# A ring of twelve tiles for the rounded exponentials, and four waits a head pair for GpSimd in an eight-core attention block

## The chip, the cores and the metric

One Trainium2 chip, all eight cores. Each core computes one of the eight images of the batch; nothing passes between cores. The metric is the device time in microseconds of the slowest core, from one launch. In the text TensorE multiplies matrices (in the profile PE, its weight loads PEld), VectorE is DVE, ScalarE is ACT, GpSimd is POOL, and SyncE (SP) issues the DMAs.

## The reference

For each image x of 1024 positions with 768 channels the reference computes x + attention(groupnorm(x)):

```
g   = (x - mean) / sqrt(var + 1e-5)          # over 32 groups of 24 channels and all positions
qkv = g @ qkv_w + qkv_b                      # 768 -> 3 x 12 heads x 64
q,k = t * cos + rot_half(t) * sin            # rotary, for q and k
att = softmax(q k^T / 8) @ v                 # 12 heads, 1024 x 1024 scores each
out = x + att @ proj_w + proj_b
```

All of it is in float32.

## The kernel before

Operands of TensorE are float32 values that were rounded to a shorter form (`f32r`). To keep the accuracy, nearly every operand is split into a rounded high part and a low part, the difference: `w_hi`, `w_lo` for weights, `xn_hi`, `xn_lo` for the normalised input, `k_hi` and the low part of k (written back into `raw_k`), `p_hi` and `p_lo` for the exponentials. A product is made of three or two matmuls.

The work goes by pairs of heads, 0 to 5 (`PAIRS`). A pair has four units: head 0 or 1, queries 0 to 511 or 512 to 1023. A unit has eight tiles of 128 keys by 512 queries, so a pair has 32 tiles (`TILES`), and every engine's program is a loop over pairs and over i = 0 to 31. For each tile:

- TensorE (`scores`, lines 1071 and 1072) makes scores two tiles ahead into one of three banks `st`;
- ScalarE (`exps`, lines 623 and 624) writes the rounded exponential `p_hi` and the full one back into `st`, two tiles ahead;
- VectorE (`p_low`, line 816) subtracts: `p_lo` = `st` - `p_hi`, also two tiles ahead;
- TensorE (`values`, lines 1084 and 1090) multiplies both with v into `u1` and `u2`;
- GpSimd (`add_up`, lines 532 and 537) adds the `p_hi` tiles two at a time into `acc`: at odd i it adds tiles i+1 and i+2, for all but the first of each unit, and after the last couple sums `acc` into `acc_sum` (line 545). ScalarE rounds that to `sum_hi` one tile into the next unit (`split_sum`, line 689, in tiles 1, 9, 17 and 25), GpSimd subtracts (`sum_lo`, line 550), and TensorE multiplies both with ones for the softmax's denominator (lines 1124, 1125).

`p_hi` has eight tiles, one for each k of a unit. `exps` of tile n therefore waits for the product of tile n-8 (`pv_done`) and for GpSimd's addition of it (`acc_done`).

Beside its own attention each pair prepares the next one, in an order written out by hand: X_PLAN says after how many tiles TensorE makes which projections into the bank `bx`; `evacuate` (line 637) copies them out; SPLIT_W = {5: "k", 13: "v", 28: "q"} says in which tile ScalarE rounds weights (line 603) and VectorE makes their low parts (`split_w`, line 805); SyncE makes the rotated copy of q and k by DMA (`rotate`, line 357); ROPE has GpSimd multiply with cos and sin (lines 517, 518), for k in tile 14; ROPE_ADD has VectorE add the two (line 822), for k in tile 19; in tile 20 ScalarE rounds k (`round_qk`, line 648) and VectorE makes its low part (`qk_lo`, line 826), and SyncE spreads both by DMA to the operand tiles. Y_PLAN spreads the maxima of the scores (TensorE line 1114, VectorE line 837) over two banks `by`; eight maxima of 512 queries give `neg_m` (line 844), which TensorE turns into a row (line 1120) that ScalarE copies into `qb` (line 661). The eight for the next pair's first unit are made in tiles 25 to 28, two in each, and the row in tile 29.

At the end of a unit ScalarE copies `u1` (line 679), VectorE makes `t` (line 849) and `att` (line 851). GpSimd multiplies `att` with the reciprocals (`normalise`, line 561) in tiles 22 and 31. In the last pair nothing is prepared; instead the output projection's weights are split (GpSimd, line 583), `att` is split (VectorE, line 868), and the first part of the output projection is made.

Each engine works through its own list in order. Engines meet only through semaphores that count up: `wlo_done` counts low parts of weights, `add_done["k"]` VectorE's adds of k, `qklo_done["k"]` low parts of k. The order of weights is W_ORDER, and SyncE's `load_w` of the next weights waits for `wlo_done` of those before, as there is one buffer `w_raw`.

The lists of tile i, in order, where the change touches them: GpSimd has `split_sum` (if i % 8 is 1), a wait in the last pair, `add_up`, `rope`, `normalise`. VectorE has `unit_sum`, the maxima, `p_low` of tile i+2, `split_next`, `rope_add`, `qk_lo`. ScalarE has `unit_out`, `exps` of tile i+2, the rows, `split_sum` (if i % 8 is 1), `evacuate`, `round_qk`, `split_next`.

## Time and profile before

| what | value |
|---|---|
| three runs, median (lowest to highest) | 520.9 us (520.32 to 522.25) |
| the profiled execution's own time | 521.43 us |
| its span, slowest core (core 4) | 519.7 us |
| spans of the eight cores | 516.9 to 519.7 us |
| busy TensorE / VectorE / GpSimd / ScalarE | 484.4 / 415.8 / 360.7 / 349.1 us |
| mean granted TensorE clock of the cores | 0.987 to 0.993 |
| matmuls / VectorE / ScalarE / GpSimd instructions | 2104 / 625 / 606 / 273 |

The page describes one execution on its slowest core. A row of a timeline has the start from the span's beginning and the duration in us, engine, line, operation, output<-inputs, shapes, how many instructions of the same kind follow each other without a gap (x2), and in brackets the idle time ahead of it and what ended that. An instruction's duration includes time in which it is held up by another engine. Pairs begin, by the first product with `p_lo` of each, at 67.0, 132.8, 202.2, 272.7, 342.8 and 412.0 us.

### The profile page before, as it was taken

The page shows a single profiled execution, that of the slowest core. Times are in us where ns is not written, and L with a number is a line of the kernel's source. Part 1 is how long each engine was busy: PE and PEld are TensorE (multiplying, and loading weights), DVE is VectorE, ACT ScalarE, POOL GpSimd, SP SyncE. Part 2 cuts the span into 40 slices and gives each one's busy share as a digit, 9 for nine tenths or more (in the row PEclk, how much of TensorE's full clock was granted, in tenths as well). Part 3 has the DMA queues.
Part 4 walks back from the last instruction along what each step waited for, and adds up shares of the span by engine and source line. Part 5 has one row for each costly group of instructions (what it writes and reads, how often), then busy time and mean ns, then how long its engine had stood idle before and what let it go on. Part 6 is the DMA issues. An engine that isn't in the chain of part 4 may idle for free.

```text
span 519.7 us, 7063 instructions; the slowest of 8 cores (516.9 to 519.7 us)
## 1 busy us (share of the span) xinstructions
PE 484.4 (93%) x2104; PEld 375.9 (72%) x2104; DVE 415.8 (80%) x625; ACT 349.1 (67%) x606; POOL 360.7 (69%) x273
## 2 busy tenths in 40 slices
PE   0899999989999999999999999999999887999997
PEld 0588577766887778887778777788777565878785
DVE  4675679989789989779888798988798798674765
ACT  0433468878778787877788687878678976454630
POOL 6000049987759999598998599995989987535510
PEclk9999999999999999999999999999999968999999
DMA  8726620330622426215324226062136544100006
GB/s 205 209 67 166 153 72 31 82 82 21 153 72 71 107 58 132 72 42 132 63 61 113 72 77 138 21 153 68 46 81 185 111 114 179 63 1 1 21 12 242
DMA packets 24229, 48.72 MB, mean 94 GB/s; under 512 B 9344, under 2 KB 9344, under 8 KB 24192
## 3 DMA queue, kind: packets, MB, share of 16 engines
q1 hardware_dynamic: 24192, 48.28, 36.1%
q8 instruction: 17, 0.28, 0.2%
q14 instruction: 20, 0.16, 0.1%
HBM read 19.80 MB, written 3.19 MB: 44 GB/s over the span
## 4 chain that ended last, share of the span: by engine, by line
PE 57%; DVE 19%; issue 10%; ACT 8%; DMA 3%; SPq 1%; POOL 1%; ACTq 0%; DVEq 0%; POOLq 0%
PE bx L1009 13%; DVE maxes L837 7%; PE bx L1027 7%; PE u L1090 5%; PE by L1114 5%; PE u L1084 5%; PE st L1072 5%; PE st L1071 5%; DVE p_lo L816 4%; PE st L1009 3%; DMA att<-xT 2%; ACT st L624 2%; DVE raw_k L822 2%; PE by L1120 2%; PE st L1027 2%
## 5 line engine op out<-in xcount | busy, mean ns | idle before, releaser
L623 ACT ACTIVATE p_hi<-st 128x512 fp32r<-128x512 f32 x192 | 114.9, 599 | 81.5 <-PE st L1072 79.5
L816 DVE TENSOR_TENSOR p_lo<-st,p_hi 128x512 fp32r<-128x512 f32 x192 | 130.5, 683 | 22.4 <-ACT st L624 21.6
L837 DVE TENSOR_REDUCE maxes<-by 128x1 f32<-128x512 f32 x192 | 124.6, 682 | 23.4 <-PE by L1114 23.2
L537 POOL TENSOR_TENSOR acc<-acc,p_hi 128x512 f32<-128x512 f32 x92 | 127.3, 1405 | 21.1 <-ACT p_hi L623 15.1
L624 ACT ACTIVATE st<-st 128x512 f32<-128x512 f32 x192 | 114.3, 595 | 0.0
L532 POOL TENSOR_TENSOR acc<-p_hi 128x512 f32<-128x512 f32 x46 | 63.0, 1392 | 48.8 <-ACT p_hi L623 47.6
L1090 PE MATMUL u<-p_lo,vs 128*128 128x512 f32 x192 | 78.5, 409 | 4.2 <-DVE p_lo L816 2.6
L1084 PE MATMUL u<-p_hi,vs 128*128 128x512 f32 x192 | 78.6, 409 | 1.5 <-issue 1.4
L1071 PE MATMUL st<-qa,ka 128*128 128x512 f32 x192 | 76.7, 400 | 0.8 <-ACT qb L661 0.8
L1072 PE MATMUL st<-qb,kb 128*128 128x512 f32 x192 | 76.5, 398 | 0.0
L1114 PE MATMUL by<-ka,qa 128*128 128x512 f32 x184 | 65.2, 410 | 4.1 <-DVE maxes L837 3.6
L1009 PE MATMUL bx<-xn_hi,w_hi 128*128 128x512 f32 x174 | 68.4, 393 | 0.2 <-DVE w_lo L805 0.2
L1009 PE MATMUL bx<-xn_hi,w_lo 128*128 128x512 f32 x174 | 68.2, 392 | 0.0
L1009 PE MATMUL bx<-xn_lo,w_hi 128*128 128x512 f32 x174 | 68.2, 392 | 0.0
L1090 PEld LDWEIGHTS u<-p_lo,vs 128*128 128x128 f32 x192 | 37.0, 193 | 16.9 <-DVE p_lo L816 5.7
L1114 PEld LDWEIGHTS by<-ka,qa 128*128 128x128 f32 x184 | 35.2, 191 | 19.3 <-DVE maxes L837 11.3
L550 POOL TENSOR_TENSOR sum_lo<-acc_sum,sum_hi 128x512 fp32r<-128x512 f32 x23 | 31.1, 1352 | 20.4 <-ACT sum_hi L689 20.0
L1084 PEld LDWEIGHTS u<-p_hi,vs 128*128 128x128 f32 x192 | 36.8, 191 | 10.1 <-issue 3.4
L1072 PEld LDWEIGHTS st<-qb,kb 128*128 128x128 f32 x192 | 36.9, 192 | 8.5
L1071 PEld LDWEIGHTS st<-qa,ka 128*128 128x128 f32 x192 | 36.8, 191 | 8.4 <-issue 0.9
L1009 PEld LDWEIGHTS bx<-xn_hi,w_hi 128*128 128x128 f32 x174 | 32.7, 188 | 8.5 <-issue 0.6
L1009 PEld LDWEIGHTS bx<-xn_hi,w_lo 128*128 128x128 f32 x174 | 32.7, 188 | 7.0
(215 smaller groups left out, 804.9 us busy)
## 6 DMA issues: line engine op xcount, KB each, us to landing
w_raw<-wqkv SPq DMA_DIRECT2D x16, 384.0 KB, 3.3
ka<-k_hi SPq DMA_DIRECT2D x24, 256.0 KB, 4.3
att<-xT SPq DMA_DIRECT2D x6, 512.0 KB, 10.0
rot<-raw_q SPq DMA_DIRECT2D x48, 64.0 KB, 2.0
qa<-q_hi SPq DMA_DIRECT2D x12, 256.0 KB, 3.0
qb<-q_hi SPq DMA_DIRECT2D x12, 256.0 KB, 3.7
qa<-raw_q SPq DMA_DIRECT2D x12, 256.0 KB, 4.3
kb<-raw_k SPq DMA_DIRECT2D x12, 256.0 KB, 4.4
```

The lines of the kernel that those rows point to most:

```text
L532: m = g.tensor_tensor(acc[:, j], p_hi[:, j], p_hi[:, 2 + j], ALU.add)
L537: m = g.tensor_tensor(acc[:, j], acc[:, j], p_hi[:, 2 * r + j], ALU.add)
L623: a.activation(p_hi[:, k], st[:, n % ST], ACT.Exp, scale=SCALE).then_inc(hi_done, 1)
L624: a.activation(st[:, n % ST], st[:, n % ST], ACT.Exp, scale=SCALE).then_inc(exp_done, 1)
L816: v.tensor_tensor(p_lo[:, n % (KT // 2)], st[:, n % ST], p_hi[:, i % KT], ALU.subtract).then_inc(lo_done, 1)
L837: v.tensor_reduce(maxes[:, i // 2, i % 2:i % 2 + 1], by[:, bank], AX.X, ALU.max, negate=True).then_inc(y_free[bank], 1)
L1009: return t_.matmul(bank, wt[:, t * P:t * P + P], xt[:, t * N + half * Q:t * N + half * Q + Q], start=i == 0, stop=i == PROD - 1)
L1071: t_.matmul(st[:, n % ST], ka[h][:, key], qa[h][:, qs], start=True, stop=False)
L1072: t_.matmul(st[:, n % ST], kb[h][:, key], qb[h][:, qs], start=False, stop=True).then_inc(st_done, 1)
L1084: t_.matmul(u1[:], vs[h][:, k, 0:2 * D], p_hi[:, k], start=k == 0, stop=k == KT - 1)
L1090: t_.matmul(u2[:], vs[h][:, k, D:3 * D], p_lo[:, n % (KT // 2)], start=k == 0, stop=k == KT - 1).then_inc(pv_done, 1)
L1114: m = t_.matmul(by[:, bank], queries[:, qt * P:qt * P + P], keys[:, kh * Q:kh * Q + Q], start=True, stop=True)
```

## The change

`p_hi` becomes a ring of twelve tiles, over which the 192 tiles of the kernel run on without regard to units; `exps`, `add_up`, `p_low` and `values` take the tile's place from its number in the whole kernel. In `exps` the two waits are for the tile twelve back. GpSimd gets four waits, for each pair that prepares a next one: in tile 5 for the low part of k's weights (VectorE makes it in tile 5), ahead of `add_up`; in tile 17, ahead of `split_sum`, for both of VectorE's adds of k (made in tile 19), and behind `split_sum`, ahead of `add_up`, for the low part of k (made in tile 20); in tile 29 for the low part of q's weights (made in tile 28), ahead of `add_up`. The space for descriptors of GpSimd's DMAs is set to 1024 bytes; GpSimd issues none.

```diff
--- before.py
+++ after.py
@@ -176,6 +176,8 @@
 
 POOL_SETUP, DVE_SETUP = 8, 6
 
+RING = 12
+
 WARM_TILE, WARM_UP = CT - 2, (8, 2, 8)
 
 
@@ -221,7 +223,7 @@
         kb = [sb(f"kb{h}", [P, N], f32r) for h in range(2)]
         SET = {"q": 3 * 16, "k": 2 * 16}
         vs = [sb(f"vs{h}", [P, KT, 3 * D], f32r) for h in range(2)]
-        p_hi, p_lo = sb("p_hi", [P, KT, Q], f32r), sb("p_lo", [P, KT // 2, Q], f32r)
+        p_hi, p_lo = sb("p_hi", [P, RING, Q], f32r), sb("p_lo", [P, KT // 2, Q], f32r)
         acc, acc_sum, sum_hi = sb("acc", [P, 2, Q]), sb("acc_sum", [P, Q]), sb("sum_hi", [P, Q], f32r)
         sum_lo = sb("sum_lo", [P, Q], f32r)
 
@@ -520,6 +522,10 @@
             def add_up(p, i):
 
                 unit, r = p * UNITS + i // KT, i % KT // 2
+
+                def tile(k):
+                    return p_hi[:, (unit * KT + k) % RING]
+
                 if r == 0:
                     return
 
@@ -529,12 +535,12 @@
 
                         pool.wait_ge(fold_done, unit)
                     for j in range(2):
-                        m = g.tensor_tensor(acc[:, j], p_hi[:, j], p_hi[:, 2 + j], ALU.add)
+                        m = g.tensor_tensor(acc[:, j], tile(j), tile(2 + j), ALU.add)
                     m.then_inc(acc_done, 1)
                 else:
                     pool.wait_ge(acc_done, unit * 3 + r - 1)
                     for j in range(2):
-                        m = g.tensor_tensor(acc[:, j], acc[:, j], p_hi[:, 2 * r + j], ALU.add)
+                        m = g.tensor_tensor(acc[:, j], acc[:, j], tile(2 * r + j), ALU.add)
                     m.then_inc(acc_done, 1)
                 if r == 3:
                     pool.wait_ge(acc_done, unit * 3 + 3)
@@ -570,8 +576,20 @@
             for p in range(PAIRS):
                 e, nxt = p + 1, p < LAST
                 for i in range(TILES):
+                    if nxt and i == 17:
+
+                        pool.wait_ge(add_done["k"], HALVES * (e + 1))
                     if i % KT == 1 and p * UNITS + i // KT:
                         split_sum(p * UNITS + i // KT - 1)
+                    if nxt and i == 5:
+
+                        pool.wait_ge(wlo_done, W_AT["k", e] + 1)
+                    if nxt and i == 17:
+
+                        pool.wait_ge(qklo_done["k"], e + 1)
+                    if e + 1 < PAIRS and i == 29:
+
+                        pool.wait_ge(wlo_done, W_AT["q", e + 1] + 1)
                     if p == LAST and i in GIVE_WAY:
 
                         pool.wait_ge(attlo_done, 2 * GIVE_WAY[i])
@@ -614,13 +632,14 @@
                 split_w(o, e, w_raw[:], w_hi[:, W_BUF[o] * C:W_BUF[o] * C + C])
 
             def exps(p, i):
-                unit, k, n = p * UNITS + i // KT, i % KT, p * TILES + i
+                n = p * TILES + i
                 act.wait_ge(st_done, n + 1)
-                if n >= KT:
-
-                    act.wait_ge(pv_done, n - KT + 1)
-                    act.wait_ge(acc_done, (unit - 1) * 3 + max(k // 2, 1))
-                a.activation(p_hi[:, k], st[:, n % ST], ACT.Exp, scale=SCALE).then_inc(hi_done, 1)
+                if n >= RING:
+
+                    unit, k = divmod(n - RING, KT)
+                    act.wait_ge(pv_done, n - RING + 1)
+                    act.wait_ge(acc_done, unit * 3 + max(k // 2, 1))
+                a.activation(p_hi[:, n % RING], st[:, n % ST], ACT.Exp, scale=SCALE).then_inc(hi_done, 1)
                 a.activation(st[:, n % ST], st[:, n % ST], ACT.Exp, scale=SCALE).then_inc(exp_done, 1)
 
             def evacuate(o, e, half):
@@ -813,7 +832,7 @@
                 if n >= KT // 2:
 
                     dve.wait_ge(pv_done, n - KT // 2 + 1)
-                v.tensor_tensor(p_lo[:, n % (KT // 2)], st[:, n % ST], p_hi[:, i % KT], ALU.subtract).then_inc(lo_done, 1)
+                v.tensor_tensor(p_lo[:, n % (KT // 2)], st[:, n % ST], p_hi[:, n % RING], ALU.subtract).then_inc(lo_done, 1)
 
             def rope_add(e, o, half):
                 cut = slice(half * Q, half * Q + Q)
@@ -1081,7 +1100,7 @@
                     if unit:
                         pe.wait_ge(t2_done, unit)
                 pe.wait_ge(hi_done, n + 1)
-                t_.matmul(u1[:], vs[h][:, k, 0:2 * D], p_hi[:, k], start=k == 0, stop=k == KT - 1)
+                t_.matmul(u1[:], vs[h][:, k, 0:2 * D], p_hi[:, n % RING], start=k == 0, stop=k == KT - 1)
                 if k == 0 and unit:
 
                     pe.wait_ge(u_free, unit)
@@ -1093,7 +1112,7 @@
                     bank, n_before = y_bank(("sum", unit))
                     if k == 0:
                         pe.wait_ge(y_free[bank], n_before)
-                    m = t_.matmul(by[:, bank], ones[:], p_hi[:, k], start=k == 0, stop=k == KT - 1)
+                    m = t_.matmul(by[:, bank], ones[:], p_hi[:, n % RING], start=k == 0, stop=k == KT - 1)
                     if k == KT - 1:
                         m.then_inc(y_done[bank], 1)
 
@@ -1261,7 +1280,8 @@
         "wp": np.ascontiguousarray(np.asarray(L0_conv_proj_w)),
         "bp": np.ascontiguousarray(np.asarray(L0_conv_proj_b).reshape(CT, P).T),
     }
-    nc = bacc.Bacc("TRN2", target_bir_lowering=False, num_devices=CORES)
+    nc = bacc.Bacc("TRN2", target_bir_lowering=False, num_devices=CORES,
+                   dynamic_dma_scratch_size=1024)
     args = [nc.dram_tensor(n, v.shape, mybir.dt.from_np(v.dtype), kind="ExternalInput").ap()
             for n, v in [("xT", xT[0]), *shared.items()]]
     out = nc.dram_tensor("yT", [C, N], mybir.dt.float32, kind="ExternalOutput").ap()
```

## Rows read from the trace of the kernel before

**Rows 1.** The page: TensorE's busy time, and the chain that ended last by engine.
```profile
PE 484.4 (93%) x2104; PEld 375.9 (72%) x2104; DVE 415.8 (80%) x625; ACT 349.1 (67%) x606; POOL 360.7 (69%) x273
...
PE 57%; DVE 19%; issue 10%; ACT 8%; DMA 3%; SPq 1%; POOL 1%; ACTq 0%; DVEq 0%; POOLq 0%
```

**Rows 2.** The list of waits (us in total, times, longest).
```profile
PE u L1090 <- DVE p_lo L816: 2.6, 5, 0.6
```

**Rows 3.** Timeline, TensorE, pair 3, tile 23: start and duration in us, line, operation.
```profile
321.67 0.39 PE L1125 MATMUL by<-sum_lo,ones 128*128 128x512 f32 x1
...
321.90 0.40 PE L1084 MATMUL u<-p_hi,vs 128*128 128x512 f32 x1
...
322.88 0.50 PE L1090 MATMUL u<-p_lo,vs 128*128 128x512 f32 x1 [0.58 <-DVE p_lo L816]
```

**Rows 4.** Timeline, GpSimd, VectorE and ScalarE, pair 3, tiles 19 to 23.
```profile
316.45 1.73 POOL L550 TENSOR_TENSOR sum_lo<-acc_sum,sum_hi 128x512 fp32r<-128x512 f32 x1
...
318.14 3.00 POOL L532 TENSOR_TENSOR acc<-p_hi 128x512 f32<-128x512 f32 x2
...
316.21 2.52 DVE L822 TENSOR_TENSOR raw_k<-raw_k,rot 128x512 f32<-128x512 f32 x2
...
318.76 1.05 ACT L648 CAST k_hi<-raw_k 128x1024 fp32r<-128x1024 f32 x1 [0.98 <-DVE raw_k L822]
```

**Rows 5.** Single lines: duration in ns, least/median/most; first and last start.
```profile
L805 DVE SCALAR_TENSOR_TENSOR w_lo<-w_raw,rstd,w_hi x16: 1007/1514/2056, 22.2 to 373.1; 128x768 fp32r<-128x768 f32 x16
...
L826 DVE TENSOR_TENSOR raw_k<-raw_k,k_hi x6: 1217/1798/2376, 56.0 to 389.6; 128x1024 fp32r<-128x1024 f32 x6
...
L822 DVE TENSOR_TENSOR raw_k<-raw_k,rot x10: 709/1772/1815, 107.4 to 386.7; 128x512 f32<-128x512 f32 x10
...
L822 DVE TENSOR_TENSOR raw_k<-raw_k,recip_b x2: 691/692/693, 45.7 to 48.2; 128x512 f32<-128x512 f32 x2
```

**Rows 6.** Timeline, the same engines, pair 3, tiles 25 to 29.
```profile
327.37 1.29 POOL L545 TENSOR_TENSOR acc_sum<-acc 128x512 f32<-128x512 f32 x1
...
332.61 2.54 POOL L532 TENSOR_TENSOR acc<-p_hi 128x512 f32<-128x512 f32 x2
...
328.80 0.61 ACT L689 CAST sum_hi<-acc_sum 128x512 fp32r<-128x512 f32 x1
...
329.62 0.60 ACT L623 ACTIVATE p_hi<-st 128x512 fp32r<-128x512 f32 x1 [0.21 <-PE st L1072]
...
331.05 0.68 DVE L816 TENSOR_TENSOR p_lo<-st,p_hi 128x512 fp32r<-128x512 f32 x1
...
335.02 0.16 DVE L844 TENSOR_REDUCE neg_m<-maxes 128x4 fp32r<-128x8 f32 x1
```

**Rows 7.** Timeline, VectorE and ScalarE, pair 2, tiles 19 and 25.
```profile
245.62 3.52 DVE L822 TENSOR_TENSOR raw_k<-raw_k,rot 128x512 f32<-128x512 f32 x2
...
258.64 0.61 ACT L689 CAST sum_hi<-acc_sum 128x512 fp32r<-128x512 f32 x1
```

**Rows 8.** Timeline, all engines, pair 0, tiles 16 to 28.
```profile
101.96 2.28 POOL L518 TENSOR_TENSOR rot<-rot,sin 128x512 f32<-128x512 f32 x1
...
119.83 1.29 POOL L550 TENSOR_TENSOR sum_lo<-acc_sum,sum_hi 128x512 fp32r<-128x512 f32 x1 [3.53 <-ACT sum_hi L689]
...
107.39 2.83 DVE L822 TENSOR_TENSOR raw_k<-raw_k,rot 128x512 f32<-128x512 f32 x2
...
121.37 0.68 DVE L816 TENSOR_TENSOR p_lo<-st,p_hi 128x512 fp32r<-128x512 f32 x1
...
119.14 0.61 ACT L689 CAST sum_hi<-acc_sum 128x512 fp32r<-128x512 f32 x1
...
116.45 0.47 PE L1084 MATMUL u<-p_hi,vs 128*128 128x512 f32 x1 [0.88 <-issue]
```

**Rows 9.** Timeline, VectorE and GpSimd, start of pair 5.
```profile
416.94 2.55 DVE L868 TENSOR_TENSOR w_hi<-att,xn_hi 128x512 fp32r<-128x512 f32 x1
...
417.64 1.30 POOL L550 TENSOR_TENSOR sum_lo<-acc_sum,sum_hi 128x512 fp32r<-128x512 f32 x1
```

## The prediction

> **What bounds the kernel now.** I read the page first: TensorE is busy for 93% of the span, and the chain that ended last is made of TensorE for 57% and VectorE for 19%, of GpSimd for 1% [rows 1]. So a gain has to appear as a shorter TensorE stall, and the next question is which stalls VectorE causes. The list of waits has one that recurs: `u<-p_lo` (the product with the low parts) waits for `p_lo`, 2.6 us in 5 waits, longest 0.6 [rows 2]. Five is the number of head pairs that prepare a next pair, and the timeline finds the wait each time at tile 23. In pair 3 the two products of tile 23 start at 321.90 and 322.88 [rows 3], 0.98 us apart, where 0.23 is the step of matmuls that nothing disturbs (321.67 to 321.90): 0.75 us lost, 0.17 more than the idle time that the row states. Over five pairs that is 2.6 + 5 x 0.17 = 3.4 us.
>
> Why is `p_lo` of tile 23 late? The timeline of the three other engines, read backwards [rows 4]: its subtraction waited for ScalarE, whose exponentials of tile 23 came after the cast `k_hi`; the cast stood idle 0.98 us for VectorE's adds of k (`raw_k<-raw_k,rot`), two in 2.52 us from 316.21. Line by line [rows 5], the ten adds take 709 ns at the least and 1772 in the median, while the same add for the first pair, made when GpSimd does nothing, takes 692. `w_lo` takes 1007 at the least and 1514 in the median, the low part of k (`raw_k<-raw_k,k_hi`) 1217 and 1798. In [rows 4] the second add can't end before GpSimd's `sum_lo` (316.45 to 318.18) has, and GpSimd's two `acc` additions behind it take 3.00 us where a couple that nothing holds takes 2.54 [rows 6]. The two engines hold each other up when both read from SBUF; that is what the new waits are aimed at.
>
> **The change, part by part.** *The ring of twelve.* It adds no instruction. An exponential now needs the products and the GpSimd addition of the tile twelve back instead of eight. No ScalarE wait in the trace before is ended by GpSimd's additions or by `u`, so alone it is worth nothing: 0. It is the cover of the next parts: in pair 3 (pairs are counted from 0) the addition of tiles 18 and 19 will end at about 322.9 (below), and with eight tiles the exponentials of tiles 24 and 25 would stand behind it. The smaller descriptor space only makes room; all DMAs are issued by SyncE. 0.
>
> *The wait for `w_lo` of k at tile 5.* VectorE saves about 0.5 us in each of four pairs (the median of 1.51 us less the 1.01 us that it takes alone [rows 5]). No TensorE wait is near it, so I cost it at nothing; what hides it is tiles 5 to 8, in which TensorE is fed; without that cover it would be a gain of 4 x 0.5 = 2 us at most. GpSimd's addition of tiles 6 and 7 moves back by up to 3 us, and behind it the sum of unit 0, which ScalarE casts at tile 9; then GpSimd waits for a DMA (the rotated q) anyway. Cover: the gap before that DMA. SyncE's queue, which loads the next weights behind `w_lo`, moves 0.5 us forward, and its copies of k by a microsecond with the cast of k (below); no DMA is added.
>
> *The wait for `w_lo` of q at tile 29.* VectorE makes it in tile 28, GpSimd is then in the additions of tile 28, and the wait stands ahead of those of tile 30: it comes when the subtraction is over. 0, between -0.2 and +0.2 us a pair.
>
> *The two waits at tile 17.* These decide. Walk through pair 3, with what is removed and what is queued behind. GpSimd is free at 316.45, where it began `sum_lo`, and now waits for the adds. They start at 316.21 as before and, not held, take about 1.4 us (2 x 0.69): until 317.6 (before 318.73, 1.1 us later). The cast starts at 317.8 (a row has to be copied first), ends at 318.85, a microsecond earlier; tile 23's exponentials end at 319.95, long before TensorE needs them. So the 0.75 us at tile 23 are gone. Meanwhile GpSimd's `sum_lo` runs from 317.7 to 319.0, holds the low part of k until then, and that takes until 320.25 (its shortest time is 1.22 [rows 5]). Only now may GpSimd add tiles 18 and 19: from 320.3 instead of 318.14. It has seven operations to the end of the unit's sum `acc_sum`, 9.2 us when nothing holds them (three couples of 2.54, the sum 1.29, gaps of 0.3 in all): to 329.5, where it was 328.66 [rows 6]. GpSimd gives 2.6 us of waiting for 1.7 us of being held: 0.85 us late.
>
> What is late next: ScalarE casts `acc_sum` into `sum_hi` in tile 25, in order ahead of tile 28's exponentials. It did so at 328.80, 0.14 us after the sum: no slack at all [rows 6]. Now the cast is at 329.6, the exponentials begin at 330.2 instead of 329.62 (0.21 us of idle time absorb a part), tile 28's `p_lo` at 331.4 instead of 331.05, and the maxima of the next pair behind it on VectorE end about 0.1 us later than before, so that `neg_m`, whose row TensorE needs in tile 29, is at 335.1 instead of 335.02 [rows 6]. TensorE had come 0.75 us earlier and gives it all back: +0.1 us for the pair. Pairs 1 and 4 have the same pattern of starts in the timeline as pair 3, so +0.3 us for the three. Pair 2 had more room: its adds began at 245.62 and took 3.52 us; now 1.4, until 247.0; then 1.05 for the cast with 0.2 of order around it, 0.2 for the port and 1.23: additions from 249.7, sum at 258.9, and the cast, at 258.64 before, is late by 0.3 us only [rows 7]. I keep half of the 0.6 us of its stall: -0.3.
>
> Pair 0 is the odd one [rows 8]. GpSimd had nothing to normalise and was far ahead: it left `rot` at 104.24, and stood 3.53 us idle before `sum_lo` at 119.83, so its sum was ready at 116.3. Now it waits from 104.24 until the adds end at 108.75 (107.39 + 2 x 0.68), subtracts until 110.1 (1.29), VectorE makes the low part until 111.35, and the sum comes at 111.4 + 9.2 = 120.6: 4.3 us later, and 1.45 us after the time of the cast (119.14). The exponentials of tile 28 follow at 121.2, `p_lo` at 122.4 instead of 121.37. From there to `neg_m` VectorE works without a gap (two maxima and one `p_lo` a tile), so the whole microsecond arrives at TensorE: +1.0. The stalls that go earlier (0.8 us at tile 23, and about 0.4 of the 0.88 before 116.45) are given back in full with it.
>
> The last pair has no such waits, but takes GpSimd 0.85 us late. At 416.94 VectorE's `att` subtraction took 2.55 us: it was held by the GpSimd operation in flight and by `sum_lo` (417.64 to 418.94) as well [rows 9]. If both slide, up to 0.8 us; if VectorE slips in between, 0. I take the middle, +0.4. The Trainium skill (SBUF — State Buffer, "Who interferes with whom") says that the first to start gets the shared ports for its whole instruction and the other is blocked until then; by that rule VectorE would lose one instruction's rest and this term would be 0, the sum 0.4 us less. The row disagrees with it here.
>
> Sum: +1.0 + 3 x 0.1 - 0.3 + 0.4 = +1.4 us. It is made against the profiled execution: span 519.7, its own time 521.4, 0.5 us above the median of 520.9 of the three runs. On the median: 522.3 us.
>
> **The rivals.** *A, the gain stays.* VectorE's time is what counts, and the late sum does not hurt, because ScalarE can take its cast late without TensorE noticing. Then the time falls by 3.4 + 0.4 = 3.8 us: 517.1. For it: GpSimd is 1% of the chain, and in pair 2 there is slack. Against it: 0.14 us of slack at the cast in pair 3, and pair 0's 1.45 us. The Trainium skill (SBUF — State Buffer, "Summary: rules for kernel authors") advises to let that engine be the blocked one which is off the critical path; by that rule this rival would hold, if GpSimd is off it at tile 25. *B, slower.* The place is ScalarE's cast in tile 25 (and pair 5's start). If the lateness passes through undamped it costs 1.45 in pair 0, 0.85 each in pairs 1, 3 and 4, 0.3 in pair 2 and 0.8 in the last: 5.1 us, 526.0. It decides where GpSimd's sum comes more than about 0.6 us after the old cast, the sum of ScalarE's and VectorE's idle time behind it; halfway, +2.6 to +5.1, is its likely size, 524.8. *C, the waits do not keep the engines apart*: GpSimd is released between the adds and the low part, and `sum_lo` meets the latter again; `w_lo` is met before the wait. Then what is won and lost is a few tenths, 521.
>
> **How the numbers follow.** My case 0.50, A 0.24, B 0.16, C 0.10. About 0.5%, 2.6 us, is what can be told from no change. Faster by that is A nearly alone and the odd chance of mine: 0.24. Slower is most of B and a tail of mine: 0.18. The rest, 0.58, is within. The range runs from A's 517.2 to 525.0, over B's likely size; what is left out is the far side of either.
>
> **What would show it.** The adds of k and the low part of k: about 690 and 1230 to 1450 ns. The wait of `u<-p_lo` at tile 23 gone. GpSimd's `acc_sum` of unit 2 about 0.9 us later against tile 16 in pairs 1 to 4, 4 in pair 0; a new wait of ScalarE's `sum_hi` for it, and TensorE's row or `by<-ka` at tiles 27 to 29 waiting more for VectorE. If `sum_hi` never waits, or waits and TensorE still passes tile 29 earlier, I am wrong and A is right; if pairs 1 to 4 each grow by over half a microsecond, B is.

## The result: 522.7 us, 0.25% above the kernel before

The changed kernel's median is 522.72 us over 20 runs, that of the kernel before 521.58 over 20 runs on the same chips; the ratio is 1.0025 with an interval of 1.0014 to 1.0036. Here and below, medians are of all runs, and ratios leave out the runs in which the cores of one die ran for long at a lower clock. The forecast was 1.4 us more, and 1.1 us (by the medians) to 1.3 us (by the ratio) more was measured. So much for the total. Its parts did not all come as forecast, and two of them missed in opposite directions.

**The page of the changed kernel** (its profiled execution took 522.42 us; the span is that of core 1, the slowest):

```profile
span 520.7 us, 7064 instructions; the slowest of 8 cores (518.0 to 520.7 us)
...
PE 482.1 (93%) x2104; PEld 374.8 (72%) x2104; DVE 404.5 (78%) x625; ACT 348.8 (67%) x606; POOL 349.4 (67%) x273
...
PE 70%; DVE 13%; ACT 6%; issue 6%; DMA 2%; POOL 2%; SPq 0%; ACTq 0%; DVEq 0%; POOLq 0%
```

Against [rows 1], VectorE and GpSimd are each 11 us less busy: they hold each other up less. VectorE's share of the chain fell from 19% to 13%. And the kernel is not faster.

**Single lines** (duration in ns, least/median/most; then the first and last start in us):

```profile
L841 DVE TENSOR_TENSOR raw_k<-raw_k,rot x10: 679/682/820, 107.0 to 386.1; 128x512 f32<-128x512 f32 x10
```
```profile
L845 DVE TENSOR_TENSOR raw_k<-raw_k,k_hi x6: 1214/1226/1347, 55.6 to 388.1; 128x1024 fp32r<-128x1024 f32 x6
```
```profile
L824 DVE SCALAR_TENSOR_TENSOR w_lo<-w_raw,rstd,w_hi x16: 1007/1112/2080, 21.8 to 372.4; 128x768 fp32r<-128x768 f32 x16
```

These answer to [rows 5]: the adds of k fell from a median of 1772 to 682 ns, the low part of k from 1798 to 1226, the low parts of weights from 1514 to 1112. The waits do keep the engines apart where they stand; the low part of v's weights, which has none, still takes up to 2080.

**The list of waits** (us in total, times, longest):

```profile
POOL acc L543 <- DVE w_lo L824: 14.3, 5, 3.7
...
POOL sum_lo L556 <- DVE raw_k L841: 9.6, 5, 4.5
PE by L1133 <- DVE maxes L856: 8.9, 12, 2.5
ACT sum_hi L708 <- POOL acc_sum L551: 8.7, 5, 2.7
...
POOL acc L538 <- DVE raw_k L845: 6.2, 5, 1.4
```

Of `u<-p_lo` waiting for `p_lo` [rows 2] one wait of 0.7 us is left, in the last pair; none is at tile 23. In its place stands the third row, TensorE's `by<-ka` waiting for VectorE's maxima (8.9 us, before 3.6), and under it the reason: ScalarE's cast `sum_hi` waits for GpSimd's `acc_sum` in all five pairs.

**The timeline of pair 3 on core 1**, in the order of cause and effect, from tile 17 of GpSimd to tile 28 of TensorE:

```profile
315.65 1.35 DVE L841 TENSOR_TENSOR raw_k<-raw_k,rot 128x512 f32<-128x512 f32 x2
...
317.08 1.30 POOL L556 TENSOR_TENSOR sum_lo<-acc_sum,sum_hi 128x512 fp32r<-128x512 f32 x1 [1.23 <-DVE raw_k L841]
...
318.34 1.23 DVE L845 TENSOR_TENSOR raw_k<-raw_k,k_hi 128x1024 fp32r<-128x1024 f32 x1 [0.74 <-ACT k_hi L667]
...
319.64 2.55 POOL L538 TENSOR_TENSOR acc<-p_hi 128x512 f32<-128x512 f32 x2 [1.27 <-DVE raw_k L845]
...
321.35 0.40 PE L1103 MATMUL u<-p_hi,vs 128*128 128x512 f32 x1
...
321.59 0.39 PE L1109 MATMUL u<-p_lo,vs 128*128 128x512 f32 x1
...
327.63 1.30 POOL L551 TENSOR_TENSOR acc_sum<-acc 128x512 f32<-128x512 f32 x1
...
328.96 0.62 ACT L708 CAST sum_hi<-acc_sum 128x512 fp32r<-128x512 f32 x1 [1.49 <-POOL acc_sum L551]
329.49 0.59 ACT L642 ACTIVATE p_hi<-st 128x512 fp32r<-128x512 f32 x1
...
330.60 0.69 DVE L835 TENSOR_TENSOR p_lo<-st,p_hi 128x512 fp32r<-128x512 f32 x1 [0.86 <-ACT st L643]
...
331.21 0.39 PE L1091 MATMUL st<-qb,kb 128*128 128x512 f32 x1
331.94 1.09 PE L1133 MATMUL by<-ka,qa 128*128 128x512 f32 x2 [0.34 <-DVE maxes L856]
```

The same couple of products before the change (core 4):

```profile
332.61 0.40 PE L1072 MATMUL st<-qb,kb 128*128 128x512 f32 x1
332.85 0.91 PE L1114 MATMUL by<-ka,qa 128*128 128x512 f32 x2
```

The two products of tile 23 are 0.24 us apart (321.35, 321.59), where [rows 3] had 0.98: the gain is there. The cast of `acc_sum` starts 0.03 us after the sum ends and had waited 1.49 us for it, where in [rows 6] it waited for nothing. Tile 28's exponentials and `p_lo` stand behind it, the maxima behind those, and the two products of maxima at 331.94 come 0.73 us after the product at 331.21 and take 1.09 us for two instead of the 0.62 of an undisturbed couple: about 0.9 us lost, where the kernel before loses 0.2 (332.61 to 332.85, then 0.91 for the two).

**Pair by pair**, mean of the eight cores, one pair being from its first product with `p_lo` to that of the next (worked out from the two traces, each of one execution; in pair 5, to the end of its last one):

| us | up to pair 0 | 0 | 1 | 2 | 3 | 4 | 5 | rest |
|---|---|---|---|---|---|---|---|---|
| before | 66.02 | 65.89 | 69.41 | 70.00 | 69.82 | 69.32 | 86.89 | 20.65 |
| changed | 66.18 | 67.48 | 69.45 | 69.93 | 69.50 | 69.14 | 86.75 | 21.09 |
| forecast of the difference | 0 | +1.0 | +0.1 | -0.3 | +0.1 | +0.1 | +0.4 | 0 |
| measured | +0.2 | +1.6 | 0.0 | -0.1 | -0.3 | -0.2 | -0.1 | +0.4 |

Pairs differ by up to 0.4 us between kernels with the same waits (the first experiment), so in the middle pairs no single difference of the table says anything; what happens inside them is read tile by tile below.

**Pair 0.** The stall behind the late cast, core 1:

```profile
108.33 1.30 POOL L556 TENSOR_TENSOR sum_lo<-acc_sum,sum_hi 128x512 fp32r<-128x512 f32 x1 [4.53 <-DVE raw_k L841]
...
120.07 0.62 ACT L708 CAST sum_hi<-acc_sum 128x512 fp32r<-128x512 f32 x1 [2.70 <-POOL acc_sum L551]
...
123.06 1.09 PE L1133 MATMUL by<-ka,qa 128*128 128x512 f32 x2 [1.40 <-DVE maxes L856]
```

Pair 0 took 66.7 and 66.8 us on cores 1 and 4, and 67.3 to 67.9 on the six others (before: 65.8 to 66.0 on all). What sets the six apart is the clock. The windows of core 0 and then of core 4 (start:end, length, busy time and count of each engine, granted TensorE clock, DMA share, GB/s):

```profile
core 0: us, PE busy (x) PEld busy (x) DVE busy (x) ACT busy (x) POOL busy (x), PEclk, DMA share, GB/s
...
122.00:126.00 4.00, 3.50 (x10) 2.59 (x10) 3.96 (x8) 2.66 (x6) 3.86 (x4) 0.67 0.01 2
...
core 4: us, PE busy (x) PEld busy (x) DVE busy (x) ACT busy (x) POOL busy (x), PEclk, DMA share, GB/s
...
122.00:126.00 4.00, 3.16 (x14) 2.03 (x14) 3.96 (x8) 3.21 (x7) 3.86 (x4) 1.00 0.00 0
```

On core 0 the granted clock falls to its lower level, 1.2 GHz, right behind the stall of 2.1 us, for a part of this window; on core 4, with the same stall, it stays at 2.4 GHz, and so it does on core 1, where 0.6 us of the stall come two tiles earlier. So pair 0 costs 0.85 us by the late cast and, where the clock falls, 0.6 to 1.1 us more.

### The profile page after: what moved, and what is told of

Read it like the earlier page. It is cut to its first block, busy times and chain, and to the rows that moved or that the text cites. A ratio compares the mean times of both kernels' runs of the same rounds, so it can differ in the third digit from the quotient of the medians.

```text
span 520.7 us, 7064 instructions; the slowest of 8 cores (518.0 to 520.7 us)
## 1 busy us (share of the span) xinstructions
PE 482.1 (93%) x2104; PEld 374.8 (72%) x2104; DVE 404.5 (78%) x625; ACT 348.8 (67%) x606; POOL 349.4 (67%) x273
## 4 chain that ended last, share of the span: by engine, by line
PE 70%; DVE 13%; ACT 6%; issue 6%; DMA 2%; POOL 2%; SPq 0%; ACTq 0%; DVEq 0%; POOLq 0%
PE bx L1028 18%; PE bx L1046 7%; PE u L1109 7%; PE u L1103 7%; PE by L1133 6%; PE st L1091 6%; PE st L1090 6%; DVE maxes L856 5%; PE st L1028 3%; DVE p_lo L835 2%; DMA att<-xT 2%; PE by L1139 2%; PE st L1046 2%; PE u L1028 2%; ACT st L643 1%
## 5 line engine op out<-in xcount | busy, mean ns | idle before, releaser
L543 POOL TENSOR_TENSOR acc<-acc,p_hi 128x512 f32<-128x512 f32 x92 | 121.5, 1342 | 31.1 <-DVE w_lo L824 14.3
L538 POOL TENSOR_TENSOR acc<-p_hi 128x512 f32<-128x512 f32 x46 | 60.6, 1338 | 54.4 <-ACT p_hi L642 47.5
L1109 PE MATMUL u<-p_lo,vs 128*128 128x512 f32 x192 | 77.1, 402 | 2.0 <-DVE att L870 1.4
```

Source lines behind the costliest of these rows:

```text
L538: m = g.tensor_tensor(acc[:, j], tile(j), tile(2 + j), ALU.add)
L543: m = g.tensor_tensor(acc[:, j], acc[:, j], tile(2 * r + j), ALU.add)
L1109: t_.matmul(u2[:], vs[h][:, k, D:3 * D], p_lo[:, n % (KT // 2)], start=k == 0, stop=k == KT - 1).then_inc(pv_done, 1)
```

## The experiments

Every kernel was compared with the kernel before on its own chip, in five rounds where nothing else is said. Twelve ran:

| kernel | us | before | ratio (interval) |
|---|---|---|---|
| ring alone | 520.81 | 521.44 | 0.999 (0.9981 to 0.9999) |
| tile 17's waits alone | 522.65 | 521.44 | 1.0025 (1.0013 to 1.0038) |
| changed, cast in tile 26 | 518.17 | 521.44 | 0.9934 (0.9917 to 0.995) |
| before, cast in tile 26 | 521.40 | 521.44 | 0.9993 (0.9982 to 1.0004) |
| changed, pair 0 without tile 17's waits | 521.15 | 521.50 | 0.9989 (0.9978 to 1.0) |
| cast in tile 26, one more wait in tile 13 | 517.69 | 521.50 | 0.993 (0.9917 to 0.9943) |
| cast in tile 26, no wait for the low part of k | 517.56 | 521.50 | 0.9921 (0.9904 to 0.9939) |
| the last, cast back in tile 25 | 523.29 | 521.76 | 1.0028 (1.0014 to 1.0043) |
| the last but one, ring of eight | 526.98 | 521.76 | 1.0113 (1.0088 to 1.0138) |
| before, GpSimd late (3 rounds) | 535.85 | 521.50 | 1.0266 (1.0248 to 1.0285) |
| ring of twelve, GpSimd late (3 rounds) | 531.61 | 521.76 | 1.0187 (1.0157 to 1.0217) |
| the last, cast in tile 26 (3 rounds) | 528.48 | 521.76 | 1.012 (1.0086 to 1.0154) |

### Which part carries the effect

The ring with none of the four waits:

```diff
-                    if nxt and i == 17:
-                        pool.wait_ge(add_done["k"], HALVES * (e + 1))
...
-                    if nxt and i == 5:
-                        pool.wait_ge(wlo_done, W_AT["k", e] + 1)
-                    if nxt and i == 17:
-                        pool.wait_ge(qklo_done["k"], e + 1)
-                    if e + 1 < PAIRS and i == 29:
-                        pool.wait_ge(wlo_done, W_AT["q", e + 1] + 1)
```

> The ring of twelve with none of the four waits. My theory (the late unit sum gives the gain back): the ring costs and brings nothing, the time is that of the kernel before within 0.5 us, tile 23's wait of u<-p_lo is there again in five pairs (0.6 us each), ScalarE's sum_hi waits for nothing. Rival (the ring's new places of the tiles, or a later reuse, cost something themselves): 1 us or more over the kernel before, with no wait that explains it.

Ratio 0.999, and pair 0 at 65.91 us as before. The ring by itself is worth 0.6 us by the median and at most 1.0 by the interval, which only just leaves out no change.

The other way about, the two waits in tile 17 stay and the ones in tiles 5 and 29 go:

```diff
-                    if nxt and i == 5:
-                        pool.wait_ge(wlo_done, W_AT["k", e] + 1)
...
-                    if e + 1 < PAIRS and i == 29:
-                        pool.wait_ge(wlo_done, W_AT["q", e + 1] + 1)
```

> Ring and the two waits of tile 17; the waits of tiles 5 and 29 are left out. My theory: as the changed kernel, +1.3 us against before (within 0.6), as the two waits of tile 17 carry both the gain and the loss; a new stall of by<-ka at tile 28 of 0.5 us in pairs 1 to 4 and about 2 in pair 0. Rival (the waits of tiles 5 and 29 matter): it is over 1 us away from the changed kernel.

Ratio 1.0025, that of the whole change, and every pair within 0.2 us of it (pair 0: 67.42). The whole effect is in tile 17; the cost of nothing for tiles 5 and 29 stands.

### Is it ScalarE's place in line?

The forecast rests on one link: the cast `sum_hi`, in line ahead of tile 28's exponentials. If that is the link, the cast can be done one tile later, behind them, and GpSimd's lateness costs nothing while the gain at tile 23 stays. Only ScalarE's loop is touched:

```diff
-                    if i % KT == 1 and before >= 0:
+                    if (i % KT == 1 and i != 25 or nxt and i == 26 or not nxt and i == 25) and before >= 0:
                         split_sum(before)
```

> The changed kernel with one thing moved: ScalarE casts the sum of unit 2 in tile 26, behind tile 28's exponentials, and not in tile 25 ahead of them (pairs 0 to 4). My theory: the stall at tile 28 goes, and the gain at tile 23 is kept: 0.5 to 0.7 us in each of pairs 1 to 4 and 1 us or more in pair 0 against before, 3 to 4.5 us against the changed kernel, so 2 to 3.5 us faster than before. Rival (the stall at tile 28 comes from VectorE's or TensorE's own order, or from GpSimd's lateness by another way, for example sum_lo): the time stays within 1 us of the changed kernel.

> The kernel before with the cast of unit 2's sum moved to tile 26 in the same way. My theory: the cast had 0.1 us of slack but was not late, so nothing is won: within 0.5 us of before. Rival (the cast's place alone is worth something, and the waits are not needed for the gain of the run with both): 1 us or more faster than before.

With the four waits the time falls to a ratio of 0.9934, without them it stays at 0.9993. This is the clearest pair of the study: the same edit is worth 4.5 us in the one kernel (from 1.2 above before to 3.3 below it) and nothing in the other. ScalarE in pair 3 (core 0), with the cast behind two exponentials:

```profile
325.44 0.60 ACT L642 ACTIVATE p_hi<-st 128x512 fp32r<-128x512 f32 x1 [0.74 <-PE st L1091]
325.94 0.59 ACT L643 ACTIVATE st<-st 128x512 f32<-128x512 f32 x1
326.46 0.61 ACT L708 CAST sum_hi<-acc_sum 128x512 fp32r<-128x512 f32 x1
```

The exponentials wait for TensorE, as they did before the change, and the cast for nothing. TensorE's stall at tile 28 is 0.18 us in each of pairs 1 to 4, as in the kernel before, where the changed kernel has 0.87 to 0.92 (means of the eight cores, beyond the undisturbed step), and pair 0 takes 64.91 us, a microsecond less than before. Only pair 5 is 1.3 us longer; of that below.

### Pair 0

In pair 0 GpSimd was far ahead, so its two waits throw its lead away. They are left out there, with the ring and all else as changed:

```diff
-                    if nxt and i == 17:
+                    if nxt and p and i == 17:
```

(at both places)

> The changed kernel without the two waits of tile 17 in pair 0 alone. My theory: pair 0 had no gain to keep but the largest loss, so it returns to 65.9 us (from 66.7 to 67.9) and its two stretches of low clock do not occur; the time is 1.3 to 1.8 us under the changed kernel, so that of the kernel before within 0.6 us. Rival (what pair 0 loses is caught up later, or the losses of the other pairs are as large): less than 0.7 us under the changed kernel.

Pair 0 is back at 65.94 us, no core shows the fall of the clock in it, and the total is 1.5 us (by the medians) to 1.9 us (by the ratios) below the changed kernel, each taken against the kernel before on its own chips: ratio 0.9989. So pair 0 is more than the whole loss, and what is left of the change is level with before.

### How much does late GpSimd work cost?

Here GpSimd is made late without being kept apart from VectorE: two more additions (into tiles that nobody reads; no output needs them) behind tile 17's `split_sum`, in the kernel before (the space for descriptors is 1024 bytes, as in the changed kernel, to make room for those tiles):

```diff
                         split_sum(p * UNITS + i // KT - 1)
+                    if nxt and i == 17:
+                        for j in range(2):
+                            g.tensor_tensor(spare[:, j], acc[:, 0], acc[:, 1], ALU.add).then_inc(spare_done, 1)
+                        pool.wait_ge(spare_done, 2 * p + 2)
```

> The kernel before, in which GpSimd makes two additions more in tile 17, behind sum_lo, into a tile that nobody reads: it becomes 2.6 us late in pairs 0 to 4, and VectorE gains nothing. It prices the lateness alone. My theory: pair 0 has 2.8 us of slack and loses nothing; pairs 1, 3 and 4 lose about 1.6 us each by the cast in tile 25, with a stall of by<-ka at tile 28, pair 2 about 1: +5 to +7 us. Rival (ScalarE's late cast costs nothing, TensorE has enough ahead): under +1.5 us.

It came out at 1.0266, 14 us instead of 5 to 7: a miss. The list of waits says where:

```profile
ACT p_hi L629 <- POOL acc L534: 12.1, 4, 3.4
```

With eight tiles the exponentials of tiles 24 and 25 overwrite `p_hi` tiles that GpSimd has not yet added; that of tile 24 waits for it in pairs 1 to 4, up to 3.4 us. That is the other consumer, the one that the prediction had said the ring covers. Pair 0, where GpSimd has its lead, took 65.92 us: nothing.

The same additions with the ring of twelve, and then with the cast in tile 26 as well:

> The run with two further additions of GpSimd in tile 17 took 14 us more, with waits of ScalarE's exponentials for GpSimd of up to 3.4 us: the eight tiles, not the cast. Here the same additions with the ring of twelve and none of the four waits. My theory (two prices of lateness, that of the ring of eight and that of the cast in tile 25): the waits of the exponentials go, and what is left is the cast's: nothing in pair 0, 1 to 1.6 us in pairs 1 to 4 with the stall of by<-ka at tile 28, +4 to +7 us against before. Rival (the cast costs nothing by itself): under +1.5 us.

> The run before this one in the list, ring and late GpSimd, with the cast in tile 26. My theory: the stall at tile 28 goes; the lateness, 2.6 us, now meets the next place, the product of sum_lo with ones in tile 29, which had 1.8 us of slack in pairs 1, 3 and 4: +1 to +3 us against before. Rival (the lateness reaches TensorE by another way than the cast): as the run with the cast in tile 25, within 1 us.

```profile
ACT sum_hi L702 <- POOL acc_sum L553: 10.6, 4, 3.6
PE by L1127 <- DVE maxes L850: 10.4, 7, 2.4
```
```profile
PE by L1137 <- POOL sum_lo L558: 3.7, 4, 1.6
```

With the ring (first fence) no exponential waits for GpSimd, but the cast does, and TensorE's stall at tile 28 is 1.5 to 2.2 us a pair (mean of the cores, beyond the undisturbed step). The loss is 9.8 us, though, and I had expected 4 to 7. In the profiled execution (533.05 us) cores 4 to 7 have a mean granted clock of 0.974 to 0.979 and lose 12.8 us in pairs 1 to 4; cores 0 to 3, at 0.987 to 0.990, lose 7.0. The two other executions that count, at 530.1 and 530.2 us with clocks of 0.983 to 0.994, are still 8.4 us up. So the clock is a part of the miss, and the rest is not explained. With the cast a tile later (second fence) that stall is gone and the next consumer shows, the sum's two products in tile 29, which wait for `sum_lo`, at 0.5 to 1.3 us. Pairs 1 to 4 cost 2.6 us together and pair 5 1.7; the time is 6.3 us (by the ratio) to 6.7 us (by the medians) up where I had expected 1 to 3, from a few runs up to 2.8 us apart, so its size stays loose. The order of consumers is what these three show: the ring's tile, then ScalarE's cast, then TensorE's sum.

### Which of tile 17's waits is needed, and is the ring?

To the changed kernel with the cast in tile 26 one wait is added, for the low part of v's weights in tile 13:

```diff
+                    if nxt and p and i == 13:
+                        pool.wait_ge(wlo_done, W_AT["v", e] + 1)
```

> The run with the cast in tile 26, and a fifth wait for GpSimd: in tile 13, ahead of the additions of tiles 14 and 15, for the low part of v's weights (pairs 1 to 4), which takes 1.5 to 2.1 us where 1.0 is its time alone. My theory: VectorE gets 0.5 to 1.0 us in tile 13; in pairs 2 and 4 the stall of by<-ka at tile 15 (0.5 us) goes; GpSimd is late by 1 us at the cast of tile 17, which has 1.2 to 2.6 us of slack: 0.5 to 1.5 us faster than the run with the cast in tile 26. Rival (the lateness hits the cast in tile 17 or the k rotation, and is paid there): not faster, or slower by up to 1 us.

Ratio 0.993, and pairs 0 to 4 within 0.02 us of those without it. It does not show what keeping the engines apart is worth there, because it does not keep them apart: the low part of v's weights still takes 2.05 to 2.07 us in pairs 2 and 4 on all eight cores, with and without the wait. It starts (230.68 us, pair 2, core 3) when GpSimd's addition in front of the wait (230.63 to 231.92) has already begun.

From the same kernel the wait for the low part of k is taken out, so that GpSimd waits for the adds alone in tile 17:

```diff
-                    if nxt and i == 17:
-                        pool.wait_ge(qklo_done["k"], e + 1)
```

> The run with the cast in tile 26, without the wait for the low part of k: GpSimd waits in tile 17 for the adds alone. My theory: the low part of k stands first in line when sum_lo ends, GpSimd is then held instead of waiting, and all the gain came from the adds: within 0.5 us of the run with the cast in tile 26. Rival (GpSimd takes the ports first and the low part of k waits for a second addition, 2.4 us as before): the low part takes 2.3 us again, and 0.5 to 1 us a pair of the gain is lost, if tile 23 has no slack.

This is the fastest version by the ratio, 0.9921, about 4 us below before, though its interval overlaps those of the two others with the cast in tile 26. The mechanism in my expectation was wrong, though, only the time was right. I had the low part first in line and hardly held; the trace has it held again, behind `sum_lo` by GpSimd's additions:

```profile
L842 DVE TENSOR_TENSOR raw_k<-raw_k,k_hi x6: 1216/1342/2360, 56.2 to 384.0; 128x1024 fp32r<-128x1024 f32 x6
```

(On this core, 6; of pairs 1 to 4 on the eight cores it takes about 2.3 us in 16 of 32, in pair 2 on every core.) It costs nothing all the same, because once the adds are short tile 23 has the time to spare, and no stall of `u<-p_lo` returns.

Two kernels then ask what that version leans on: the cast put back into tile 25, and the ring put back to eight.

```diff
-RING = 12
+RING = 8
```

> The changed kernel without the wait for the low part of k, the cast in tile 25 as in the changed kernel. My theory: in the run with the cast in tile 26 this wait brought nothing; with the cast in tile 25 it costs, by the 0.3 to 0.5 us by which it makes GpSimd later: 1 to 3 us faster than the changed kernel, so -1.5 to +0.5 us against before. Rival (GpSimd is held for as long as it would have waited): within 0.5 us of the changed kernel.

> The fastest run so far (cast in tile 26, in tile 17 the wait for the adds alone) with a ring of eight tiles instead of twelve. My theory: GpSimd adds tiles 18 and 19 about 1.3 us later than in the kernel before, the exponentials of tile 24 wait for it by up to 1.5 us, and 0.5 to 1.5 us a pair are lost in pairs 1 to 4: slower by 2 to 6 us than with twelve. Rival (the ring is not needed where GpSimd waits for the adds alone): within 0.7 us of the same with twelve.

Without the later cast the ratio is 1.0028, where I had expected 1 to 3 us less than the changed kernel: GpSimd's sum comes 0.3 to 0.5 us earlier in pairs 2 to 4 and they are shorter by as much, but pair 0 still loses 1.2 us against before, pair 1 loses 0.7 (on cores 4 to 7 the granted clock is 0.86 to 0.88 in 134 to 150 us), and pair 5 gives back 0.8. Without the ring it is 1.0113, and the row of the late kernel is back:

```profile
ACT p_hi L639 <- POOL acc L538: 8.8, 4, 2.8
```

So the ring, worth 0.6 us at most by the median when alone, is worth 9.4 us (by the medians; 10 by the ratios) under the waits.

### The last pair

Pair 5 came out 0.1 us shorter where +0.4 was forecast, and 1.3 longer with the cast in tile 26. Its rows explain both. VectorE and GpSimd at its start, first the changed kernel (core 1), then the one with the cast in tile 26 (core 0):

```profile
416.21 2.22 DVE L887 TENSOR_TENSOR w_hi<-att,xn_hi 128x512 fp32r<-128x512 f32 x1
418.35 1.75 DVE L887 TENSOR_TENSOR w_lo<-att,xn_hi 128x512 fp32r<-128x512 f32 x1
...
416.05 1.83 POOL L601 TENSOR_TENSOR xn_lo<-rot,xn_hi 128x768 fp32r<-128x768 f32 x1
417.84 1.70 POOL L556 TENSOR_TENSOR sum_lo<-acc_sum,sum_hi 128x512 fp32r<-128x512 f32 x1
```
```profile
412.16 2.92 DVE L887 TENSOR_TENSOR w_hi<-att,xn_hi 128x512 fp32r<-128x512 f32 x1
415.00 1.75 DVE L887 TENSOR_TENSOR w_lo<-att,xn_hi 128x512 fp32r<-128x512 f32 x1
...
410.93 1.83 POOL L601 TENSOR_TENSOR xn_lo<-w_raw,xn_hi 128x768 fp32r<-128x768 f32 x1
412.72 1.81 POOL L601 TENSOR_TENSOR xn_lo<-rot,xn_hi 128x768 fp32r<-128x768 f32 x1
414.49 1.71 POOL L556 TENSOR_TENSOR sum_lo<-acc_sum,sum_hi 128x512 fp32r<-128x512 f32 x1
```

Before, the two subtractions took 2.55 [rows 9] and 0.68 us, from start to end 3.2; in the changed kernel, where `sum_lo` has slid behind the first, they take 3.9, and with the cast in tile 26 4.6. Pair 5 follows them in these three kernels, in two levels: 85.7 to 85.8 and 87.1 to 87.4 us before, 86.5 to 86.6 and 88.2 changed, 87.1 to 87.3 and 88.7 to 88.9 with the cast in tile 26. The lower level of the changed kernel is 0.8 us up, that of the other 1.5. The upper ones are 0.9 and 1.5 up, but they scatter more: the ring alone has 87.9 to 88.1 there, and 85.7 to 85.8 at the lower level as before. The mean hides it, because six cores were at the upper level before and one after. The two levels are the clock again. The windows of one stretch, first the kernel before (core 1 with 85.8, core 4 with 87.3), then the changed one (core 0 with 86.6, core 1 with 88.2):

```profile
core 1: us, PE busy (x) PEld busy (x) DVE busy (x) ACT busy (x) POOL busy (x), PEclk, DMA share, GB/s
...
430.00:450.00 20.00, 16.14 (x69) 12.44 (x70) 17.30 (x27) 10.22 (x18) 14.11 (x10) 1.00 0.40 119
...
core 4: us, PE busy (x) PEld busy (x) DVE busy (x) ACT busy (x) POOL busy (x), PEclk, DMA share, GB/s
...
430.00:450.00 20.00, 17.28 (x67) 12.86 (x66) 16.54 (x26) 9.96 (x19) 14.03 (x11) 0.91 0.32 118
```
```profile
core 0: us, PE busy (x) PEld busy (x) DVE busy (x) ACT busy (x) POOL busy (x), PEclk, DMA share, GB/s
...
430.00:450.00 20.00, 16.08 (x69) 12.09 (x68) 17.79 (x26) 10.01 (x18) 15.27 (x11) 1.00 0.48 151
...
core 1: us, PE busy (x) PEld busy (x) DVE busy (x) ACT busy (x) POOL busy (x), PEclk, DMA share, GB/s
...
430.00:450.00 20.00, 16.05 (x62) 11.92 (x61) 16.54 (x26) 9.25 (x18) 14.01 (x11) 0.91 0.41 122
```

A core at the upper level is one whose granted clock falls in this stretch (0.91 over 20 us instead of 1.00); so it is for all eight cores of both kernels, of the ring alone and of the one with the cast in tile 26. What decides which cores get it was not found.

The first two subtractions are not the whole of it. In the version with the wait for the adds alone they take 3.0 us on five cores (3 to 7), and pair 5 is 86.8 to 86.9 us on four of these all the same. There the third is held, 1.2 us before the change (core 3):

```profile
416.77 4.02 DVE L884 TENSOR_TENSOR w_lo<-att,xn_hi 128x512 fp32r<-128x512 f32 x1
```

## Why the prediction was right, and where not

**The ring, and the waits in tiles 5 and 29: 0.** Shown, by the first two experiments. That the ring covers the later parts is shown by the ring of eight, 9.4 us slower.

**The gain at tile 23.** Shown in [rows 3] against its timeline after; the mean over the cores between the two products was 0.49 to 0.82 us a pair before, and nothing after. The forecast's 0.75 us was a little small: the step behind a product that waited is 0.1 us longer too, and on five of the 32 cores and pairs (pairs 1 to 4) a second stall of 0.6 us in the next tile went with it. In all, TensorE comes from tile 22 to tile 26 0.83 to 0.94 us sooner in each of pairs 1 to 4.

**The way round by ScalarE's cast.** This was the step that decided against rival A, and it held in each link: the sum of pair 3 comes 0.8 us later against tile 16 on most cores (forecast 0.85), that of pair 0 4.2 (4.3), the cast waits, tile 28 stalls. Moving the cast takes all of the new stall away. The advice of the Trainium skill (SBUF — State Buffer, "Summary: rules for kernel authors") to let the engine off the critical path be the blocked one would have given rival A's time here; the trace disagrees, as GpSimd, 1% of the chain before, had 0.14 us at the cast [rows 6]. It holds once the cast is in tile 26: there the time is 3.3 us below before, and rival A had 3.8.

**Pairs 1, 3 and 4: +0.3 forecast, -0.5 measured.** A mis-sized term, and the step that failed is "gives it all back". The gain is 0.83 to 0.94 us a pair, and from tile 26 to tile 31 only 0.7 comes back, where the forecast gave back 0.85. That leaves 0.1 to 0.2 us a pair, 0.5 for the three, as measured. In pair 3, tile 31 stands 0.1 us earlier against tile 16 than before, not 0.1 later.

**Pair 2: -0.3 forecast, -0.1 measured.** On the two cores where both adds had been long (1 and 4) the cast came 0.4 us later (forecast 0.3), and tile 31 0.55 earlier: beside the stall at tile 23 they had lost 0.6 us at tile 24, and that did not come back. The six others, where one of the adds had been short before, had only the 0.7 us at tile 23, which came back whole; tile 31 is 0.0 to 0.1 later. The forecast was read from one core, one of the two.

**Pair 0: +1.0 forecast, +1.6 measured.** The mechanism gives 0.85, on the two cores that keep their clock: 2.2 us more up to tile 28, less 1.4 between tiles 23 and 24 (0.8 of it before `u<-p_lo`), and 0.1 behind it. The forecast had 1.45 us of lateness arriving as 1.0, which is near. The fall of the clock on the other six was not in the forecast; it is the step that was missing.

**The last pair: +0.4 forecast, -0.1 measured.** The middle between 0 and 0.8 was the wrong choice: the slide came whole, 0.8 us on the lower level and 0.9 on the upper. That the mean does not show it is the clock's doing, which fell on fewer cores. The rule of the Trainium skill (SBUF — State Buffer, "Who interferes with whom"), one instruction and then free, was read in the prediction as 0 for this term. In the changed kernel the trace agrees with the rule for each subtraction by itself: the first is held to the end of the instruction in flight (416.05 to 417.88), the second to the end of `sum_lo` (417.84 to 419.54), and the 0.8 us come of there being two of them. Elsewhere the trace disagrees with the rule. In pair 5 of the kernel with the cast in tile 26 VectorE starts at 412.16 behind a GpSimd instruction that ends at 412.76, and is held through the whole of the next, from 412.72 to 414.53.

So the total was near in part by luck. In the two profiled executions, falls of the clock that only the changed kernel has in pair 0 (+0.75 in the mean) and falls that it has on fewer cores in pair 5 (-0.9) about cancel. Without the clock the terms measured are +0.85 for pair 0, -0.5 for the four middle pairs and +0.8 for the last, together +1.1 against the +1.4 forecast. Over all runs that count the mean granted clock is 0.992 for the kernel before, 0.989 for the changed one and 0.991 for that with pair 0 freed, so the fall in pair 0 is no accident of one execution, while its being made up for in pair 5 may be one; how the terms add up in the median is not shown to better than about 1 us. The stretch behind pair 5 is 0.1 to 0.6 us longer in nine of the thirteen other kernels, the ring alone (21.02) among them, and is left unexplained.

## What to carry to other kernels

A wait put on an engine that has time to spare is paid by whoever takes its results next in an in-order queue, so follow its lateness from consumer to consumer (here a tile of the ring, ScalarE's cast, TensorE's sum) and look at the slack of each before counting the gain. If the queue of the consumer leaves room, move the consumer back by one place together with the wait: here that made a loss of 1.2 us into a gain of 3 to 4, while neither the waits nor the move did anything good alone, and without the ring both together lose 5. Read every core, and compare cores with the same granted clock, before a difference of a microsecond is put down to a mechanism.

## What the runs showed of the hardware that was not expected

A stall of TensorE of about 2.1 us, in a stretch where it is otherwise busy, was followed on six of eight cores by a fall of the granted clock to 1.2 GHz, which cost 0.6 to 1.1 us more. Over the three kernels with that stall in pair 0 (the changed one, tile 17's waits alone, and the one with the adds alone and the cast in tile 25) the clock fell between 118 and 130 us on 14 of 24 cores; over the ten kernels with no new stall there, on none of 80. So the stall brings the fall about, but does not decide on which core. Behind the 0.9 us stalls of pairs 1 to 4 in the changed kernel's execution the granted clock stayed at 1.00 on all eight cores.

VectorE's subtraction of two SBUF tiles was held across more than one GpSimd instruction: 2.5 us in the kernel before [rows 9], 2.9 with the cast in tile 26 and 4.0 in the version with the wait for the adds alone, where the same operation takes 0.68 alone. In each it ended about 0.55 us after the second GpSimd instruction. The two engines' loss is mutual: GpSimd's `sum_lo`, 1.30 us elsewhere, takes 1.70 beside it.
